# Linear attention with a sign-quantized gate on eight cores: when the second half's statistics run, and on which engine

**Trace summary.** One profiled execution on the slowest core, in us unless ns is written; L12 is line 12 of the kernel. 1 busy time (PEld: TensorE's weight loads), 2 busy tenths in 40 slices (PEclk: granted clock), 3 DMA queues, 4 the chain that ended last, 5 costly groups with the idle time before them and its releaser, 6 DMA issues.

```text
span 1339.7 us, 15632 instructions; the slowest of 8 cores (1330.2 to 1339.7 us)
## 1 busy us (share of the span) xinstructions
PE 976.3 (73%) x4433; PEld 427.5 (32%) x4433; DVE 336.3 (25%) x673; ACT 257.0 (19%) x391; POOL 236.7 (18%) x266
## 2 busy tenths in 40 slices
PE   0001514663999999999999999999444589988883
PEld 0001101221343444344444443444222234433331
DVE  1456043224002000200000002200576545523233
ACT  1233012111111111011111111221232322252000
POOL 3000300000005600383000000442620200013330
PEclk9999857776999999899999999999655699989898
DMA  9942820000008000805000001886000385539893
GB/s 156 184 103 63 96 31 1 0 1 1 1 2 126 0 1 0 121 7 47 1 1 1 0 1 32 75 77 54 1 1 1 59 157 148 155 58 178 172 180 120
DMA packets 141296, 80.87 MB, mean 60 GB/s; under 512 B 71408, under 2 KB 137120, under 8 KB 141216
## 3 DMA queue, kind: packets, MB, share of 16 engines
q0 software_dynamic: 93120, 37.78, 25.9%
q1 hardware_dynamic: 43872, 37.90, 10.2%
q10 hardware_dynamic: 4224, 4.19, 1.1%
HBM read 109.22 MB, written 8.40 MB: 88 GB/s over the span
## 4 chain that ended last, share of the span: by engine, by line
PE 60%; DVE 14%; DMA 14%; issue 5%; ACT 3%; DVEq 1%; POOL 1%; SPq 1%; ACTq 0%; POOLq 0%
PE pb L658 17%; PE pb L677 17%; PE pb L785 8%; PE pb L901 7%; DMA xres<-xT 6%; DMA xf<-xq 5%; DVE otile L855 3%; DVE s L579 2%; PE pb L959 2%; DMA xbf<-xoq 2%; DVE s L576 2%; PE pb L682 1%; PE pb L663 1%; PE pb L637 1%; DVE outF L974 1%
## 5 line engine op out<-in xcount | busy, mean ns | idle before, releaser
L658 PE MATMUL pb<-WkB,xbf 128*128 128x512 bf16 x1024 | 244.7, 395 | 4.9 <-DMA lhsT<-sr 4.9
L677 PE MATMUL pb<-WvB,xbf 128*128 128x512 bf16 x1024 | 232.1, 380 | 0.0
L658 PEld LDWEIGHTS pb<-WkB,xbf 128*128 128x128 bf16 x1024 | 100.6, 101 | 124.7 <-issue 26.7
L677 PEld LDWEIGHTS pb<-WvB,xbf 128*128 128x128 bf16 x1024 | 94.9, 98 | 120.3 <-issue 14.5
L959 PE MATMUL pb<-outT,WcolO 128*128 128x512 bf16 x512 | 117.0, 390 | 21.4 <-DVE outF L966 19.1
L901 PE MATMUL pb<-xn2T,SgB 128*128 128x512 bf16 x512 | 114.3, 386 | 10.0 <-ACT SgB L890 10.0
L785 PE MATMUL pb<-xn_own,Wcol 128*128 128x512 bf16 x512 | 112.4, 383 | 2.2 <-DVE KVbf L714 2.2
L669 ACT ACTIVATE Ktile<-pb,grd 128x512 bf16<-128x512 f32 x64 | 44.0, 688 | 311.2 <-PE pb L663 274.0
L178 POOL DMA_DIRECT2D WcolO<-woT x64 | 47.6, 769 | 272.8 <-ACT gRaw L944 128.0
L380 PE MATMUL pb<-onescf,s 128*128 128x1 f32 x16 | 4.5, 347 | 125.0 <-DVE s L366 124.3
L178 POOL DMA_DIRECT2D Wcol<-wqT x64 | 47.6, 768 | 270.4 <-DVE rows_o L740 223.1
(11 more groups left out here) (103 smaller groups left out, 756.4 us busy)
## 6 DMA issues: line engine op xcount, KB each, us to landing
WsB<-wsT SPq DMA_DIRECT2D x64, 256.0 KB, 4.8
WkB<-wkT POOLq DMA_DIRECT2D x16, 512.0 KB, 13.9
WvB<-wvT POOLq DMA_DIRECT2D x16, 512.0 KB, 23.3
Wcol<-wqT POOLq DMA_DIRECT2D x64, 128.0 KB, 5.0
WcolO<-woT POOLq DMA_DIRECT2D x64, 128.0 KB, 5.4
xres<-xT SPq DMA_DIRECT2D x16, 512.0 KB, 5.7
yT<-outF SPq DMA_DIRECT2D x16, 512.0 KB, 4.6
xf<-xq SPq DMA_DIRECT2D x8, 512.0 KB, 7.9
```

The lines of the kernel that those rows point to most:

```text
L658: te(lambda E, kc=kc, kb=kb, tc=tc, p=p: E.matmul(out=pb[kb][:, 0:DTILE], lhsT=xbf[:, kc * SEQ + tc * 128:kc * SEQ + tc * 128 + 128], rhs= ...
L677: te(lambda E, kc=kc, vb=vb, tc=tc, p=p: E.matmul(out=pb[vb][:, 0:DTILE], lhsT=xbf[:, kc * SEQ + tc * 128:kc * SEQ + tc * 128 + 128], rhs= ...
```

**Timings so far.**

| What | us |
|---|---|
| time, median of 2 runs | 1340.7 (1340.57 to 1340.82) |
| the profiled execution: its own time | 1341.3 |
| its span on the slowest core (core 5) | 1339.7 |
| spans of the eight cores | 1330.2 to 1339.7 |
| TensorE matmul busy | 976.3 (73%) |
| VectorE / ScalarE / GpSimd busy | 336.3 / 257.0 / 236.7 |
| TensorE idle before the statistics matmuls of the other half (L588), 8 waits | 101.7 |
| one token tile of block 0 at full clock (start of V products, 203.33 to 211.31) | 7.98 |
| TensorE idle before the flush transpose, own half / other half | 4.59 / 2.30 |
| K products of a tile after a long idle / at full clock | 5.4 to 5.7 / 3.6 |
| one VectorE add into s1 or s2 (128x256) | 0.42 |
| GpSimd idle between dependent operations of xn_own, mean | 0.13 to 0.19 |

**Task.**

```python
xn = (x - mean(x)) / sqrt(var(x) + 1e-5)           # over the last axis
Q, K, V = relu(xn @ Wq.T + bq), relu(xn @ Wk.T + bk), xn @ Wv.T + bv   # 16 heads of 128
decay = exp(-pos / n);  Q, K = Q * decay, K * decay
KV   = einsum('bhnd,bhne->bhde', K, V);  Ksum = K.sum(axis=2)
out  = einsum('bhnd,bhde->bhne', Q, KV) / (Q . Ksum + 1e-6)
s    = out @ Wo.T + bo
g    = silu((layernorm(xn) @ sign(W).T) * max|W| * gamma + beta)
y    = x + s * g
```

**Patch.** The sums of squares of the other half (`s2`) are added on GpSimd (`gp`) in place of VectorE (`ve`). The four slabs of statistics follow the token tiles 3, 4, 5 and 6 in place of 0, 2, 4 and 6, and the flush follows tile 6 in place of tile 7. The first transfer of the other half waits for ScalarE's work up to that point.

```diff
+        d_own_done = ("ac", P.cur("ac"))
         for q in range(NQ):
             for pl in range(TC // 2):
...
-                        "(kc p) t -> p kc t", p=128), "gx1")
+                        "(kc p) t -> p kc t", p=128), "gx1",
+                    deps=([d_own_done] if q == 0 and pl == 0 else []))
...
-                        d2 = ve(lambda E, k2=k2: E.tensor_copy(
+                        d2 = gp(lambda E, k2=k2: E.tensor_copy(
                             out=s2[:, :], in_=xsq[:, k2 * 256:(k2 + 1) * 256]),
                             deps=[dQ] + prev_su)
...
-                        d2 = ve(lambda E, k2=k2: E.tensor_tensor(
+                        d2 = gp(lambda E, k2=k2: E.tensor_tensor(
                             out=s2[:, :], in0=s2[:, :],
                             in1=xsq[:, k2 * 256:(k2 + 1) * 256], op=ALU.add),
                             deps=[dQ, d2])
...
                 if dt == 0 and own_side:
-                    if tc % 2 == 0:
-                        emit_oth_stats(tc // 2, kb, vb)
-                    if tc == TC - 1:
+                    start_tc = TC - 1 - TC // 2
+                    if start_tc <= tc < TC - 1:
+                        emit_oth_stats(tc - start_tc, kb, vb)
+                    if tc == TC - 2:
                         flush_half(1)
```

**Predicted.** TensorE was taken not to be the limit where the change acts: it waits at the statistics matmuls for transfers and sums. Savings of 19.6 + 5 + 4 = 28.6 us gave 1312 us, range 1302 to 1330 us.

**Outcome.** Faster: a run takes 2.2% less time than it did.

The changed kernel takes 1312.35 us (median of 9 runs, 1309.59 to 1316.15); the kernel before, run beside it, has a median of 1341.21 us. Two of its eight runs took 1367.9 and 1457.7 us, in a slower state into which some runs fall, and the ratio goes by the fast runs alone. The ratio is 0.978 with a 95% interval of 0.9762 to 0.9798: faster by 2.2%, about 29 us.

What follows compares the result with a forecast made beforehand.

Steps and rivals of the forecast that it cites:

- a wait filled with token tiles: TensorE before the other half's first statistics: three more tiles first take 19.6 us, 155.8 to 175.4, off the path.
- the adds on GpSimd: Other half's statistics slabs: squares and four GpSimd adds, a round 3.65 us behind its square, save about 5 us in all.
- the earlier flush: Flush one tile earlier: hides 4.90 us lhsT wait and about 2 us slow restart, exposes about 2.3 us; 4 us saved.
- The new wait on ScalarE: Before the other half's first transfer: removes and adds nothing, since lhsT2 copies ahead in the queue already wait for later rows.
- Everything behind it is matmul work and moves with it: Stages behind the flush: all matmul work, so they start earlier by whatever is saved ahead of them.
- The way in which the time was to end slower: Statistics slabs: float32 GpSimd adds at 1.16 us make each slab 7.5 us longer, kernel about 1347 us; slower, chance 0.04.

**Why the prediction was right.**

The prediction of 1312 us (1302 to 1330) met the measured 1312.35 us. It added up three terms: 19.6 us for a wait filled with token tiles, 5 us for the adds on GpSimd and 4 us for the earlier flush. They can be judged one by one, by the start of the Q products, the stage behind K and V: 828.5 us before, 800.4 us after, medians of eight cores.

**The main cause is the wait for the other half's transfers, filled with token tiles: right.** Before, TensorE stood still from the end of the first token tile at 155.8 us to the landing at 175.4 us, because the statistics of the first slab stood in its queue behind that tile and waited for all sixteen transfers. After, three more tiles come first, and TensorE was busy in all 37 us from 139 to 176 us in place of 16.9, while the transfers landed no earlier (176.4 us). With only the first slab put back behind tile 0 the Q products started 18.4 us later and the kernel took 1329.3 us in place of 1312.4, 17.0 us more. The prediction said 19.6 us for this term, so it is 1 to 3 us too large.

**GpSimd in place of VectorE for half of the adds saves little: right, 5 us predicted.** With the order of before and GpSimd alone the kernel took 1334.6 us against 1341.4, and the Q products started 4.5 us earlier; with the new order and VectorE alone it took 1321.6 us, and they started 5.7 us later than in the changed kernel. The reason given held too: each slab's four squares stand on ScalarE behind the evictions of the tile just done, each square waits for the adds of the one before (one buffer of squares), and TensorE waits behind the last add. From square to square it took 4.96 to 5.19 us with eight vector adds between and takes 4.81 us with four GpSimd adds (185.28 to 190.09 us); only the first round of the first slab, in which the adds of both engines overlap, still takes 5.19 us (180.09 to 185.28). Two rounds before, on core 5:

```profile
221.21 1.06 ACT L555 ACTIVATE xsq<-xbf 128x1024 bf16<-128x1024 bf16 x1 [3.91 <-DVE s L579]
...
226.31 1.06 ACT L555 ACTIVATE xsq<-xbf 128x1024 bf16<-128x1024 bf16 x1 [4.04 <-DVE s L579]
...
231.48 1.06 ACT L555 ACTIVATE xsq<-xbf 128x1024 bf16<-128x1024 bf16 x1 [4.11 <-DVE s L579]
```

The estimate had been 4.71 us, a square of 1.06 us and 3.65 us behind it. The add came out as estimated, 0.67 us; the idle time between two dependent adds was 0.20 us and not 0.16. Four adds at the predicted figures are 3.3 us; the rest of the 3.65, for handing over between ScalarE and GpSimd, was not worked out, and measured 0.26 us on the way there and 0.20 us on the way back. One part was missing from the sum: the sums on VectorE are now ready when the tile's matmuls end, so the first of the four statistics matmuls of each later slab runs ahead of the wait. Against the kernel with the new order and VectorE alone, the wait in such a slab is 1.0 to 1.3 us shorter (20.69 against 19.64 us in the second), and the whole stretch from the end of the tile to the next K products 1.4 us. The first slab gains only 0.8 us.

The Trainium skill, "GPSIMD Engine Reference", section "Engine selection", sends elementwise adds to VectorE and calls GpSimd about 2 times slower. This trace has 0.67 against 0.42 us, 1.6 times, and the chain gained all the same, since half of the adds left it.

**The earlier flush saves about 4 us: right in the sum, but by luck, since two of its parts were off and made up for each other.** With the flush put back behind tile 7 the Q products started 3.8 us later and the kernel took 1317.1 us. The prediction set a hidden wait of 4.90 us for lhsT and a hidden slow start of K products of about 2 us against 2.3 us newly exposed. The wait for lhsT is hidden as said; it is 4.96 us with the flush put back. Newly exposed are 1.1 us and not 2.3. The 2.3 came from the wait of 4.59 us before the transpose of the own half; the wait measured behind the last slab is 3.41 us against 2.31. The own half's wait held a load of an activation table on ScalarE, just ahead of the square root, which the other half's flush does not show (core 7, after):

```profile
135.93 1.28 ACT L425 ACT_TABLE_LOAD   x1 [7.43 <-DVE gsv L422]
```

The slow start, in turn, gave 0.5 us and not 2. On core 7 the K products behind the waits take 8.9 us more than at full clock with the four slow starts of the changed kernel, and 9.4 us more with the five of the kernel whose flush was put back. Why the slow starts differ in length from place to place stays open.

**The new wait on ScalarE does nothing: right by the trace, not tried alone.** ScalarE's last operation of the own half, the square root, ends at 137.4 us; the first transfer of the other half is issued at 142.75 us, right behind the lhsT2 copies of the same queue, which had waited for the store of rows computed after that square root. The kernel before, which has no such wait, has the same 5.3 us between the two (136.83 to 142.14 us, core 5).

**"Everything behind it is matmul work and moves with it": loosely argued, though the saving did arrive.** The chain of waits of the output stage is led by reloads of x, not by matmuls (51.9% of it from 1150 us on, on core 5 after). The length of what follows differs from core to core: from the start of the Q products to the end it is 500.7 to 511.1 us over the eight cores after, 502.4 to 511.4 before. The kernel time is that of the slowest core, so it takes part in this spread: the new order without GpSimd lost 9.3 us in time and 5.7 us at the Q products. Averaged over the eight cores and over the runs that its ratio goes by, its span is 5.8 us above that of the changed kernel (1311.2 against 1305.4), as the Q products say; the rest is how far the slowest core lies behind the others. The same mean is 1333.2 us before, so the whole change gives 27.8 us by it. What makes one core's output stage longer than another's, the reloads or something else, stays open.

The way in which the time was to end slower was a GpSimd add with a float32 result at the price of 512 columns, 1.16 us. At 0.67 us it did not come about. Its price was also set too high: with the prediction's other figures, an add of 1.16 us makes a round 1.5 to 1.7 us longer than before, so a slab 6 to 7 us and not 7.5, and the kernel 1341 to 1344 us and not 1347.

**What to carry to other kernels.**

Where an engine works in program order and an instruction in its queue waits for a transfer, count how much independent work stands behind it in that queue: three tiles of 8 us, placed ahead, hid 18.4 us of waiting for a transfer without making it shorter. A chain in which two engines hand work back and forth (here square, four adds, square) gets little faster when half of the adds move to another engine; what is saved is read from the distance of two squares, not from the busy time. A wait that ends before a matmul isn't the whole price of a stall: compare from the end of the work before it to the next useful work.

**What the runs showed of the hardware.**

Adds on VectorE and GpSimd slow each other when they overlap. In the changed kernel it happens only in the first slab, where VectorE's sums had not yet run ahead. The timeline of both engines after, core 7:

```profile
182.14 0.67 POOL L581 TENSOR_TENSOR s<-s,xsq 128x256 f32<-128x256 f32 x1 [0.21 <-POOL s L574]
182.44 0.64 DVE L578 TENSOR_TENSOR s<-s,xbf 128x256 f32<-128x256 f32 x1 [0.17 <-DVE s L578]
183.02 0.66 POOL L581 TENSOR_TENSOR s<-s,xsq 128x256 f32<-128x256 f32 x1 [0.21 <-POOL s L581]
183.26 0.70 DVE L578 TENSOR_TENSOR s<-s,xbf 128x256 f32<-128x256 f32 x1 [0.17 <-DVE s L578]
184.13 0.42 DVE L578 TENSOR_TENSOR s<-s,xbf 128x256 f32<-128x256 f32 x1 [0.17 <-DVE s L578]
184.23 0.85 POOL L581 TENSOR_TENSOR s<-s,xsq 128x256 f32<-128x256 f32 x1 [0.55 <-POOL s L581]
```

A vector add that starts while a GpSimd add runs takes 0.64 or 0.70 us in place of 0.42 and ends 0.27 to 0.28 us after it (182.81 to 183.08 us, 183.68 to 183.96 us); the GpSimd add that starts during a vector add takes 0.85 us in place of 0.67. The Trainium skill, "SBUF — State Buffer", section "Who interferes with whom", says that a vector instruction with two inputs in SBUF and a GpSimd instruction that reads SBUF share a port that one of them holds to its end; the fixed distance behind the GpSimd add agrees with that.

A chain of dependent vector adds alone steps by 0.60 us (0.43 us and 0.17 us idle), while the two chains in turn on one engine stepped by 0.53 us (217.94, 218.47, 219.00 us before). So moving one chain away made the other a little slower per add, which costs nothing here, since it runs ahead.

TensorE's granted clock was 0.55 in the wait from 181 to 201 us and 0.58 in the first 7 us after the flush (300 to 307 us), near its lower level of 1.2 GHz, and 1.00, its upper level of 2.4 GHz, from 307 to 335 us; the K products behind a wait took 5.1 to 6.4 us in place of 3.6. The lines of the profile after, columns as in the stretches above:

```profile
181.00:201.00 20.00, 1.66 (x7) 1.58 (x7) 4.65 (x12) 3.32 (x4) 10.76 (x16) 0.55 0.00 0
...
300.00:307.00 7.00, 6.94 (x19) 2.37 (x20) 0.28 (x1) 0.00 (x0) 1.06 (x2) 0.58 0.02 4
307.00:335.00 28.00, 28.00 (x136) 11.94 (x135) 0.00 (x0) 4.96 (x8) 0.00 (x0) 1.00 0.00 1
```

So each stall also costs 1.5 to 2.8 us behind it. The changed kernel has four such restarts in this stretch, and the kernel before had five; on core 7 they add up to 8.9 and 10.0 us, so the one that fell away gave about 1 us.
